# Attention phases: a third PSUM bank for the query-key logits, turned maxima in the projection bank, context sums on GpSimd, first logits ahead of the other projections

### Which function is being tuned?

```python
x = x + L0_xattn(layernorm(x), ctx_1024, mask, Wq, Wk, Wv, Wo)  # softmax(q k^T / sqrt(8) + mask) v Wo, 512 keys
x = x + L0_ffn(layernorm(x), ...)
x = x + L1_xattn(layernorm(x), ctx_1024, W, b)                  # x W1^T + (sum over the context) W2^T / 512 + b
x = x + L1_ffn(layernorm(x), ...)
x = x + L2_xattn(layernorm(x), ctx_1024, ...)                   # causal, 256 keys, low-rank updates and biases
...                                                             # L2_ffn, L3_xattn, L3_ffn
```

### What does the change do?

- `a_bank` has three banks (0, 1 and 7), and a tile of query-key logits goes to bank number modulo 3 and waits for the maximum of the tile three before.
- The turned maxima go to `misc`, in turn with the projections; each user waits for the copy of the one before.
- The context sums go from one DVE reduction each to nine adds on POOL that halve the width each time; the first two stand after POOL's split of k(1) and after `split_max(0,0)`, the others at h = 7.
- At the start: x is turned into banks 2 to 5; all far tiles are normalised by DVE; v(0), q(0) and q(1) are projected into logits banks; `program` begins without waiting for the last copies of x, q(1) and v(0), which it waits for before the first key-query logits. ACT instead of SP issues `q_out(0)`, and ACT issues the stacked queries between its copies of x. The two clears of `o_bank` are dropped; layer 2's row of output biases moves into the loop.

The diff, cut to its core:

```diff
-        a_bank, b_bank, o_bank, misc, m_bank = c.bank[0:2], c.bank[2:4], c.bank[4:6], c.bank[6], c.bank[7]
+        a_bank, b_bank, o_bank, misc = [c.bank[0], c.bank[1], c.bank[7]], c.bank[2:4], c.bank[4:6], c.bank[6]
+        x_bank = c.bank[2:6]
...
-                parts_out(0, first=True)
+                k_out(0)
...
+                FOLDS = 8
+                def sum_ctx(b):
+                    pool.wait_ge(ctx_in[b % 2], 16 * (b // 2 + 1))
+                    halves = Count(pool, fold, FOLDS * b)
+                    halves.link(nc.gpsimd.tensor_tensor(half_sum[:, :], ctxT[:, b % 2, 0:CTX // 2], ctxT[:, b % 2, CTX // 2:CTX], ALU.add))
+                    n = CTX // 4
+                    while n > 1:
+                        halves.link(nc.gpsimd.tensor_tensor(half_sum[:, 0:n], half_sum[:, 0:n], half_sum[:, n:2 * n], ALU.add))
+                        n //= 2
+                    nc.gpsimd.tensor_tensor(c.ctx_sum[:, b:b + 1], half_sum[:, 0:1], half_sum[:, 1:2], ALU.add).then_inc(summed, 1)
...
+                if not causal:
+                    sum_ctx(0)
                 split_max(chain, 0, 0)
+                if not causal:
+                    sum_ctx(1)
...
-                for o in o_bank:
-                    nc.vector.memset(o[:, :], 0.0).then_inc(setup, 1)
...
-                normalise_x(far, far_by_act, 1)
+                normalise_x(far, 1)
...
-                            nc.vector.tensor_reduce(least, a_bank[t][:, :], AX.X, ALU.max, negate=True).then_inc(max_done, 1)
+                            nc.vector.tensor_reduce(least, a_bank[(2 * n + t) % 3][:, :], AX.X, ALU.max, negate=True).then_inc(max_done, 1)
...
-                reach(act, out_q, 48)
-                reach(act, out_k, 48)
+                reach(act, parts_q, 1)
+                for first, n in ((0, 3), (3, 2), (5, 1)):
+                    nc.scalar.dma_start(*q_slots(0, first, n)).then_inc(out_q, 16)
+                keep_xT(1)
                 for g in range(2):
+                    reach(act, out_q, 48)
                     for par in range(2):
                         nc.scalar.dma_start(*stacked(QS, q_dram, 0, g, par)).then_inc(stack[0][g], 16)
-                act.wait_ge(var, 5)
-                for t in far_by_act:
...
-                for q in range(1, 4):
-                    keep_xT(q)
+                    keep_xT(2 + g)
                 keep_k(1)
-                keep_q(1)
+                keep_q(1, b_bank[1])
                 act.wait_ge(setup, 1)
-                keep_v(0)
+                keep_v(0, b_bank[0])
...
-                    reach(pe, max_done, 2 * n + t - 1)
+                    reach(pe, max_done, 2 * n + t - 2)
...
                     reach(pe, parts_m, 2 * b + g + 1)
-                    reach(pe, rows_m, 2 * (b - 1) + g + 1)
-                    out = m_bank[:, :].bitcast(BF16)
+                    out = misc[:, :].bitcast(BF16)
...
                     reach(pe, aug[0][0], 32)
+                    reach(pe, kept_n, 4)
+                    reach(pe, full_q, 2)
+                    reach(pe, full_v, 1)
                     heads_together(masked, 0, 0, 0, H - LAG)
...
                             if h == LAG + 1:
+                                reach(pe, full_q, min(i + 3, B))
+                                reach(pe, rows_m, 2 * i + 1)
                                 turn_max(i, 1)
                             if h == 5 and i + 1 < B:
-                                reach(pe, full_q, min(i + 3, B))
-                                reach(pe, x_done, i - 1)
+                                reach(pe, rows_m, 2 * i + 2)
                                 project_v(i + 1)
...
                             if h == LAG + 9 and i + 1 < B:
+                                reach(pe, full_v, i + 2)
+                                reach(pe, x_done, i)
                                 turn_max(i + 1, 0)
...
-                project_q(0, m_bank)
-                for q in range(1, 4):
-                    turn_x(q)
+                project_q(0, a_bank[2])
+                turn_x(1)
+                project_v(0, b_bank[0])
+                turn_x(2)
+                turn_x(3)
                 reach(pe, full_k, 1)
                 project_k(1)
-                reach(pe, full_k, 2)
-                project_q(1)
-                reach(pe, full_q, 2)
-                project_v(0)
+                pe.wait_ge(kept_n, 2)
+                project_q(1, b_bank[1])
...
-                pe.wait_ge(kept_n, 4)
+                pe.wait_ge(full_q, 1)
                 pe.wait_ge(setup, SETUP)
```

More of the change, by code:

```diff
@@ L329, in stacked, with q_slots @@
             return stack_of[64 * par:64 * par + QROWS, p, 4 * g:4 * g + 4, :], slots_of
+        def q_slots(b, first, n):
+            return q_dram[b % 2, first:first + n].rearrange("s r k -> r s k"), q_part[:, 0:n, :]
         def logits_slot(i, h):
@@ L537, in _ @@
                                 op()
+                        if h == 7 and i + 2 < B and not causal:
+                            sum_ctx(i + 2)
                         if h == LAG + 7 and i + 1 < B:
@@ L559, in normalise_x @@
                     dve.wait_ge(stat, last)
-                    rstd, shift = c.rstd[:, first:last], c.shift[:, first:last]
+                    rstd = c.rstd[:, first:last]
                     nc.vector.tensor_scalar(rstd, c.mean_var[:, first:last, 1], EPS, None, ALU.add).then_inc(var, 1)
@@ L564, in normalise_x @@
                     dve.wait_ge(var, 2 * n + 2)
[L565 to L567 removed]
                     for t in tiles:
[L569 to L571 removed]
+                        nc.vector.tensor_scalar(c.xn[:, t, :], c.x[:, TPB + t, :], c.mean_var[:, t, 0:1],
+                                                c.rstd[:, t:t + 1], ALU.subtract, ALU.mult).then_inc(scaled, 1)
                 def split_q(b):
@@ L749, in keep_xT @@
                     act.wait_ge(turned_n, q + 1)
-                    nc.scalar.copy(c.xnT[:, 512 * q:512 * q + 512], c.bank[q][:, :]).then_inc(kept_n, 1)
+                    nc.scalar.copy(c.xnT[:, 512 * q:512 * q + 512], x_bank[q][:, :]).then_inc(kept_n, 1)
                 act.wait_ge(var, 1)
@@ L817, in project_q, with project_v @@
                     nc.tensor.matmul(bank[:, 0:TOK], w[:, 0, :], c.xnT[:, TOK * b:TOK * b + TOK], start=True, stop=True).then_inc(proj_q, 1)
-                def project_v(b):
+                def project_v(b, bank=misc):
                     for t in range(kt_n):
-                        out = misc[:, P * t:P * t + P]
+                        out = bank[:, P * t:P * t + P]
                         last = nc.tensor.matmul(out, ctxT[:, b % 2, P * t:P * t + P], w[:, 2, :], start=True, stop=True)
@@ L837, in logits_qk @@
                         return
-                    reach(pe, max_done, 2 * n + t - 1)
-                    last = nc.tensor.matmul(a_bank[t][:, :], QS[rows, p, j, P * t:P * t + P], KS[rows, p, j, :], start=True, stop=True)
+                    reach(pe, max_done, 2 * n + t - 2)
+                    out = a_bank[(2 * n + t) % 3][:, :]
+                    last = nc.tensor.matmul(out, QS[rows, p, j, P * t:P * t + P], KS[rows, p, j, :], start=True, stop=True)
                     for m in range(PARTS if masked else 0):
-                        last = nc.tensor.matmul(a_bank[t][:, :], c.ident_bf[:, :], mask_q[:, m, t, :], start=False, stop=True,
+                        last = nc.tensor.matmul(out, c.ident_bf[:, :], mask_q[:, m, t, :], start=False, stop=True,
                                                 skip_group_check=True)
@@ L939, in program @@
                         heads_together(masked, None, None, 0, h)
+                        if h == 4 and causal:
+                            reach(pe, full_k, 2)
+                            nc.tensor.matmul(misc[:, 0:P], bias_vv[:, :], w[:, 3, :], start=True, stop=False)
+                            nc.tensor.matmul(misc[:, 0:P], c.ones[0:1, :], bias_row[0:1, 1, :], start=False, stop=True).then_inc(bias_row_out, 1)
                         if h == 8:
+                            reach(pe, full_k, 2)
+                            reach(pe, bias_kept, 1 if causal else 0)
                             turn_max(0, 0)
                     reach(pe, aug[0][0], 32)
+                    reach(pe, kept_n, 4)
+                    reach(pe, full_q, 2)
+                    reach(pe, full_v, 1)
                     heads_together(masked, 0, 0, 0, H - LAG)
@@ L989, in turn_x @@
                 def turn_x(q):
+                    pe.wait_ge(scaled, 4 * q + 4)
                     for t in range(4 * q, 4 * q + 4):
-                        if t in far_by_act:
-                            pe.wait_ge(scaled_act, far_by_act.index(t) + 1)
-                        else:
-                            pe.wait_ge(scaled, t + 1 - len([u for u in far_by_act if u < t]))
-                        last = nc.tensor.transpose(c.bank[q][:, P * (t % 4):P * (t % 4) + P], c.xn[:, t, :], c.ident[:, :])
```

(1 more changed line is left out.)

56 lines of the change are left out of this document (20 added, 36 removed).

### What does the profiler show before the change?

The page is one execution under the profiler, slowest core; times in us unless marked ns, Lnnn a source line. Parts: engine busy times, 40 slices in busy tenths (PEclk is TensorE's granted clock), DMA queues, the critical chain, the costliest instruction groups (busy, mean ns, idle before and its releaser), DMA issues. The chain is left out here.

```text
span 1511.2 us, 21359 instructions
## 1 busy us (share of the span) xinstructions
PE 1000.7 (66%) x6395; PEld 577.1 (38%) x6396; DVE 669.3 (44%) x2207; ACT 489.5 (32%) x981; POOL 422.5 (28%) x618
## 2 busy tenths in 40 slices
PE   3899999779775899368878209994197200699400
PEld 1233333435653565223333206662165100577300
DVE  5788887343334233455563403333355610233222
ACT  2477777523211233234454103331144000133100
POOL 2222220045202103155553160004500077000375
PEclk6599999879856999666586559997599555699755
DMA  5245543100040111224341011111110011355312
GB/s 188 99 137 170 173 129 117 53 1 0 1 172 16 37 42 39 60 86 137 124 135 68 11 53 35 42 42 41 54 35 8 3 50 52 105 139 140 88 52 68
DMA packets 110219, 113.39 MB, mean 75 GB/s; under 512 B 11738, under 2 KB 92396, under 8 KB 108980
## 3 DMA queue, kind: packets, MB, share of 16 engines
q1 hardware_dynamic: 102532, 96.82, 20.6%
q0 software_dynamic: 7168, 14.69, 3.2%
q10 hardware_dynamic: 432, 0.79, 0.2%
HBM read 66.78 MB, written 45.09 MB: 74 GB/s over the span
## 5 line engine op out<-in xcount | busy, mean ns | idle before, releaser
L1716 POOL DMA_INDIRECT e_back<-rows_out,e_pos x112 | 106.0, 947 | 392.6 <-DMA rows_out<-e_y 359.4
L633 DVE TENSOR_REDUCE a_neg_max<-bank 128x1 f32<-128x512 f32 x256 | 166.6, 686 | 41.8 <-PE bank L839 38.3
L1707 POOL DMA_INDIRECT rows_in<-xn,e_pos x112 | 109.4, 977 | 260.0 <-DVE e_pos L1869 144.4
L703 ACT ACTIVATE wb<-bank 128x512 f32<-128x512 f32 x256 | 145.2, 600 | 51.1 <-PE bank L861 50.5
L1959 PE MATMUL bank<-ident,e_xs 128*128 128x128 f32 x192 | 56.3, 296 | 154.5 <-DMA e_xs<-rows_in 150.3
L2065 DVE COPY e_xT<-bank 128x128 f32<-128x128 f32 (+1 forms) x96 | 40.3, 420 | 175.0 <-PE bank L1959 173.3
L628 DVE CUSTOM_DVE_ANT_0 bank<-bank,a_tri 128x128 f32<-128x128 f32 (+1 forms) x256 | 84.7, 387 | 56.5 <-PE bank L835 56.0
L839 PE MATMUL bank<-a_KS,a_QS 48*128 48x512 bf16 x256 | 102.3, 418 | 9.2 <-DVE a_neg_max L633 3.4
L861 PE MATMUL bank<-a_QS,a_KS 51*128 51x256 bf16 x512 | 92.5, 279 | 5.4 <-ACT wb L703 2.1
L1959 PEld LDWEIGHTS bank<-ident,e_xs 128*128 128x128 f32 x192 | 28.6, 150 | 163.4 <-issue 160.8
L2071 DVE TENSOR_TENSOR e_h<-e_silu,bank 128x512 f32<-128x512 f32 x64 | 44.0, 688 | 91.2 <-PE bank L1976 46.5
(11 more groups left out here) (285 smaller groups left out, 2072.4 us busy)
## 6 DMA issues: line engine op xcount, KB each, us to landing
rows_in<-wa SPq DMA_DIRECT2D x8, 1024.0 KB, 9.0
wa<-in_f_w SPq DMA_DIRECT2D x8, 1024.0 KB, 7.2
e_xs<-rows_in SPq DMA_DIRECT2D x32, 256.0 KB, 2.9
rows_out<-e_y SPq DMA_DIRECT2D x32, 256.0 KB, 2.3
a_KS<-a_k_dram SPq DMA_DIRECT2D x32, 192.0 KB
wa<-in_f_w SPq DMA_DIRECT2D x8, 768.0 KB, 7.0
wb<-in_f_w SPq DMA_DIRECT2D x8, 768.0 KB, 10.3
a_QS<-a_q_dram SPq DMA_DIRECT2D x56, 96.0 KB
```

The costliest lines, as they stand in the source:

```text
L633: nc.vector.tensor_reduce(least, a_bank[t][:, :], AX.X, ALU.max, negate=True).then_inc(max_done, 1)
L703: nc.scalar.activation(E[:, h % EBUFS, 512 * u:512 * u + 512], b_bank[u][:, :], ACT.Exp).then_inc(exp_done, 1)
L1707: pool.indirect_dma_start(out=c.rows_in[:, :], out_offset=bass.IndirectOffsetOnAxis(ap=pos[:, K * t + j:K * t + j + 1], axis=0), in_=c.xn[ ...
L1716: pool.indirect_dma_start(out=back[:, n % BACK, :], out_offset=None, in_=rows_out[:, :], in_offset=bass.IndirectOffsetOnAxis(ap=pos[:, n:n ...
```

### How long did it take before?

| | |
|---|---|
| median of three runs (lowest, highest) | 1510.6 us (1507.96, 1512.53) |
| the profiled execution: its own time, its span from first to last instruction | 1513.01 us, 1511.2 us |
| mean granted TensorE clock in the span | 0.77 of 2.4 GHz |
| PE, PEld busy | 1000.7, 577.1 us |
| DVE, ACT, POOL busy | 669.3, 489.5, 422.5 us |
| layer 0's attention; layer 2's attention | about 0 to 282 us; 617 to 831 us of the span |

### What happened to the run time?

Run time went down by 0.74%.

The changed kernel takes 1498.9 us in the median of 18 runs (1489.8 to 1505.5), the kernel before 1509.8 on the same chip (18 runs, 1502.7 to 1524.2): ratio 0.9926, 95% interval 0.9904 to 0.9947, 8 to 14.5 us less. 10.7 less was forecast. The execution profiled after was a quick one, 1489.8 us with a span of 1488.0, so the two traces lie 23.2 us apart: 10.0 up to layer 0's last addition to x (1.5 of them ahead of its first key-query logits), 3.0 in layer 2's start, 3.2 in its loop, 6.9 in phases that the change doesn't touch. Only stages whose clock is alike can be compared.

A forecast was written before the change was run, and what follows sets the result against it. PE, with gaps, was taken to bound layer 0's loop, PE at a reduced clock layer 2, and a chain through SP's queue each start. Terms -10 + 0.8 - 2.5 + 1 = -10.7 took 1510.6 to 1500 us, range 1493 to 1512.

The forecast's parts named there:

- Third bank, -10: Layer 0's loop: a third query-key bank removes PE's waits for DVE's maxima, 1.45 us in each of seven batches.
- The rival that ACT takes every gap: Layer 0's loop: ACT's two banks take every gap DVE gives up, the third bank buys nothing; 1510 us, chance 0.16.
- Sums hidden on POOL: Context sums moved from DVE take 3.5 us a batch in POOL's idle time, costing 0 in the loop.
- Layer 0's start, +0.8: Three more normalised tiles on DVE delay the mask reduction and the chain behind it: 0.8 us more.
- Layer 2's start, -2.5: New order ends keep_q(1) 2.2 to 2.9 us sooner and the chain follows: 2.5 us less, bounds 0 and 3.
- Shared bank, +1: Turned maxima in the projection bank give PE new waits, mainly in layer 2's loop: 1 us more, bounds 0 and 4.
- a sign of being wrong: The prediction is wrong if, among other signs, turn_max waits over half a microsecond for ACT or DVE.
- The first rival: Layer 0's start: POOL's idle time not tied to the reduction, steady part at about 49, 6 us sooner; 1493, chance 0.13.
- The sum: Whole kernel: -10 + 0.8 - 2.5 + 1 = -10.7 us, from a median of 1510.6 to 1500 us.

The follow-up runs named there:

- the third kernel: The changed kernel with the context sums back on VectorE, keeping three query-key banks, shared projection bank and new start; ratio 0.9938 to the kernel before.
- the changed kernel's second trace: The changed kernel itself run once more, nothing changed, beside a later version on one chip; median 1496.6 us, ratio 0.9904 to the kernel before.
- the second of the four kernels: The changed kernel with two query-key banks and the turned maxima in their own bank with the old PE waits; 1505.0 us, ratio 0.9986 to the kernel before.

### Why was the prediction right?

- *Third bank, -10:* right in mechanism, and in size for a batch at the full clock: 1.43 against 1.45. That DVE's slips and the sums are one thing, counted once, is what the third kernel shows. The size is in part luck. The working lets ACT take up a tenth of DVE's 1.6 us of waits; in one batch ACT's waits rose by 1.5 us (6.0 to 7.5), and the batch shrank all the same, so waits of weight loads can't be added up to a batch's time. The rival that ACT takes every gap was right about the waits and falls on the time. Nor did the loop give seven times 1.43: 8.5 us in this trace, and 5.1 in the changed kernel's second trace (223.1 us), where the granted clock is 0.77 in the mean from 225 to 240 us.
- *Sums hidden on POOL:* right, 3.4 us each; with three banks the batch is 26.57 with them on either engine.
- *Layer 0's start, +0.8:* neither this nor its opposite is shown. The key-query logits came 1.5 us sooner here and 1.8 in the second trace, but hardly by the change. The three added tiles cost what was said. Timeline of DVE before and after:

```profile
16.53 2.39 DVE L570 TENSOR_SCALAR xn<-x,mean_var,rstd 128x128 f32<-128x128 f32 x9
```

```profile
15.55 3.16 DVE L588 TENSOR_SCALAR xn<-x,mean_var,rstd 128x128 f32<-128x128 f32 x12
```

 What stands ahead of them varies from trace to trace (with the new start they begin at 15.6 to 16.7 us), so that the reduction starts at 23.3 to 24.4 us with the new start and at 23.53 and 23.44 with the old. POOL's idle time behind it, which the prediction took as fixed at 11.49 us, varies more: 8.8 to 11.8 us over nine traces, 10.30 in the one after. With the new start the key-query logits come at 52.7 to 55.5 us in the six traces whose rows SP issues, with the old at 55.4 and 55.0. A late one, POOL and PE in the second of the four kernels:

```profile
35.71 1.14 POOL L458 TENSOR_TENSOR a_k_full<-a_k_full,a_k_part 128x512 f32<-128x512 f32 x1 [11.76 <-issue]
```

```profile
55.19 0.39 PE L868 MATMUL bank<-a_QS,a_KS 51*128 51x256 bf16 x1 [5.76 <-DMA a_QS<-a_m_rows]
```

 The chain behind the idle time (POOL's split to key-query logits, 20.0 us before, 19.9 after) is the one named.
- *Layer 2's start, -2.5:* -3.0, and 3.2 by the old start put back. Its inside was off: keep_q(1) came 4.3 us sooner in the phase, not 2.2 to 2.9, and 1.3 of that is lost again ahead of SP's first load of the stacks, which comes 7.7 us after keep_q(1) begins instead of 6.4; from there the chain is as long as it was (9.7 and 9.8 us). SP's first load before:

```profile
650.32 0.73 SPq L384 DMA_DIRECT2D a_KS<-a_k_dram  x1
```

- *Shared bank, +1:* the waits are over twice what I said (9.7 us against 4, up to 1.1 each; I had called half a microsecond a sign of being wrong), yet their price is not seen beside the clock's spread. That PE would have stood before the maxima rows anyway (24.7 us there) may be why; it is not shown. Not settled.
- *The first rival* had its condition wrong and its price right, by another path. It needed the idle time to be free of the reduction; without the reduction the idle time is gone, so the two belong together. But it put the key-query logits at about 49 us if the idle time went, and without the reduction they come at 48.9; there PE waits 4.0 us for the rows' DMA, not for the thirteen heads of maxima that the rival counted. This change left the reduction in.
- *The sum:* -10.7 against 10.9 less in the medians is closer than its terms are. The third bank gave less than its 10 in layer 0's loop, the two starts more than was said, of which layer 0's part lies within the spread of the traces, and the shared bank's price is unknown.

### What carries over to other kernels?

Give a spare bank to the rotation whose wait binds, and find out which by trying: the wait with the larger total need not be it. Here the short waits for DVE (1.6 us a batch) were worth 0.93 to 1.43 us, the long ones for ACT (6.0 us) nothing until the query-key tiles ran out. Two edits that take away the same slip are worth less than their sum (here 0.50 and 1.43 us gave 1.43), so test each with and without the other. Moving work ahead in a start earns only what the chain to the next dependent step allows: follow it through POOL and the DMA queue first. A gain of a microsecond at a start needs more than one trace of each kernel, when one idle time in its chain varies by three.

### What was not expected of the hardware?

After the partition reduction POOL stood idle for 8.8 to 11.8 us in nine traces (11.49 before, 10.30 after); without the reduction it began with its input. The Trainium skill (GPSIMD Engine Reference, Instruction dispatch) gives about 6 us for the first call of a freshly loaded kernel; the measured idle time is about one and a half times to twice that, and no run here shows whether such a load is what fills it.

The same layer-2 loop takes 168.0 us at a granted clock of 0.75, 171.3 at 0.65, 175.0 and 176.8 at 0.60 (the changed kernel twice, then the third kernel and the one without the reduction, whose layer 2 is the same): 9 us between executions, more than most edits here.
